# The end of the attention and the first FFN unit in one sequence per engine

### What does this kernel compute?

```python
def attention(h):                 # per batch, 16 heads of 32, chunks of 64 rows
    q, k, v = heads(h @ Wq.T + bq), heads(h @ Wk.T + bk), heads(h @ Wv.T + bv)
    g = sigmoid(heads(h @ Wg.T + bg))
    q, k = elu(rope(q)) + 1, elu(rope(k)) + 1
    for each chunk i:
        S += k_i.T @ v_i; Z += k_i.sum()
        out_i = g_i * (q_i @ S) / (q_i @ Z + 1e-6)
    return out @ Wo.T + bo
def ffn(h):
    topw, topi = top_k(softmax(h @ Wr), 4); topw /= topw.sum()
    shared = (silu(h @ Wsg) * (h @ Wsu)) @ Wsd * sigmoid(h @ Wse)      # 1408 wide
    slot = position of the token in its expert's list, dropped from 64 on
    ye = (silu(xe @ Wg[e]) * (xe @ Wu[e])) @ Wd[e]                     # 352 wide
    return shared + sum over the token's experts of topw * ye
sa, ca, ga, sb, cb, gb = split(silu(c) @ wmod)    # ga, gb kept at least 0.25 from zero
x = x + ga * attention(layernorm(x) * (1 + ca) + sa)
out = x + gb * ffn(layernorm(x) * (1 + cb) + sb)
```

### What does the change do?

The last three steps of the attention are no longer steps of the loop body. Each engine gets a `tail` in which their pieces stand in one list with pieces of FFN unit 0: gate and up of chunks 0 and 1 and the gate of chunk 2, with what ScalarE and VectorE do for them. Some transposes go to other PSUM banks. The first shared weights are loaded and split within step (7, 1), which also takes on the states of the last tile. The buffer `xhat` is gone (its norm is worked out in place), and the first tokens of the FFN lie elsewhere in the area. In the FFN, expert matrices are loaded later (the second pair's behind the reading of the slot numbers), and the routing's pieces stand at other places in units 0 to 2.

```diff
-STATIC_TAIL = [(7, 0), (7, 1), (8, 0)]
-def run_steps(eng, step, prepare=lambda part: None, begin_ffn=lambda part: None):
+LAST = (7, 1)
+def last_step(j, b):
+    return isinstance(j, int) and (j, b) == LAST
+def run_steps(eng, step, tail, prepare=lambda part: None):
     with eng.Fori(*LOOP_J) as j:
         step(j, 0)
         step(j, 1)
-    for j, b in STATIC_TAIL:
-        step(j, b)
-    begin_ffn(0)
-    step(8, 1)
-    begin_ffn(1)
-    step(9, 0)
-    begin_ffn(2)
+    step(7, 0)
+    step(*LAST)
+    tail()
...
-        self.ws = [cut(c * cols, cols).rearrange("p (s n) -> p s n", s=2) for c in range(GROUP)]
-        self.hT = [self.token_view(cut(GROUP * cols, SUB * 2 * D)), None]
-        used = GROUP * cols + SUB * 2 * D
+        tokens = SUB * 2 * D
+        at = lambda c: c * cols + (tokens if c else 0)
+        self.ws = [cut(at(c), cols).rearrange("p (s n) -> p s n", s=2) for c in range(GROUP)]
+        self.hT = [self.token_view(cut(cols, tokens)), None]
+        used = GROUP * cols + tokens
...
+    def gate_silu(self, act, q, r):
+        act.wait_ge(self.gate_mm, q + 1)
+        if q:
+            act.wait_ge(self.gu_done, q)
+        self.nc.scalar.activation(self.sil[:], self.pair[r][0][:], ACT.Silu).then_inc(self.sil_done, 1)
+    def mid_high(self, act, q, r):
+        act.wait_ge(self.gu_done, q + 1)
+        self.nc.scalar.copy(self.guT[r][:, 0], self.gu).then_inc(self.gu_hi, 1)
+    def mid_mult(self, dve, q, r):
+        dve.wait_ge(self.up_mm, q + 1)
+        dve.wait_ge(self.sil_done, q + 1)
+        if q:
+            dve.wait_ge(self.gu_hi, q)
+            dve.wait_ge(self.gu_lo, q)
+        self.nc.vector.tensor_tensor(self.gu, self.sil[:], self.pair[r][1][:], ALU.mult).then_inc(self.gu_done, 1)
+    def mid_low(self, dve, q, r):
+        dve.wait_ge(self.gu_hi, q + 1)
+        self.nc.vector.tensor_tensor(self.guT[r][:, 1], self.gu, raw(self.guT[r][:, 0]), ALU.subtract)\
+            .then_inc(self.gu_lo, 1)
...
+                    if last_step(j, b):
+                        sp.wait_ge(xhat_done, NT)
+                        shared.load_gu(sp, 0)
...
-                def begin_ffn(part):
-                    if part == 0:
-                        sp.wait_ge(g_mm, NT)
-                        sp.wait_ge(h2T_out, 16 * B * SUB)
-                        shared.load_gu(sp, 0)
-                        shared.load_tokens(sp, 0)
-                    elif part == 1:
-                        shared.load_gu(sp, 1)
-                        shared.load_down(sp, 0)
-                    else:
-                        shared.load_gu(sp, 2)
-                        shared.load_down(sp, 1)
-                run_steps(sp, step, prepare, begin_ffn)
+                def tail():
+                    sp.wait_ge(v_mm, NT)
+                    sp.wait_ge(h2T_out, 16 * B * SUB)
+                    shared.load_tokens(sp, 0)
+                    sp.wait_ge(hT_mm, NT)
+                    shared.load_down(sp, 0)
+                    store_x2(8, 0)
+                    shared.load_gu(sp, 1)
+                    load_xres(8, 0)
+                    store_h2(8, 0)
+                    shared.load_gu(sp, 2)
+                    store_h2T(8, 0)
+                    shared.load_down(sp, 1)
+                    store_x2(8, 1)
+                    store_h2(8, 1)
+                    store_x2(9, 0)
+                    store_h2T(8, 1)
+                    store_h2(9, 0)
+                    shared.load_down(sp, 2)
+                    store_h2T(9, 0)
+                run_steps(sp, step, tail, prepare)
...
+                def tail():
+                    block_diagonal(8, 0, 0)
+                    block_diagonal(8, 0, 1)
+                    scaled_bias(8, 0)
+                    scaled_bias(8, 1)
+                    root2(8, 0)
+                    root2(8, 1)
...
+                    if last_step(j, b):
+                        act.wait_ge(k_mm, NT)
+                        shared.gu_high(act, 0, 0)
...
+                def tail():
+                    act.wait_ge(qT_mm, NT)
+                    qT_copy(8, 0, bank[1])
+                    oT_high(8, 0)
+                    h2T_high(8, 0, bank[2])
+                    shared.down_high(act, 0, 0)
+                    act.wait_ge(q_mm, NT)
+                    shared.gu_high(act, 1, 1)
+                    shared.gate_silu(act, 0, 0)
+                    oT_high(8, 1)
+                    h2T_high(8, 1, bank[3])
+                    act.wait_ge(g_mm, NT)
+                    shared.mid_high(act, 0, 0)
+                    shared.gu_high(act, 2, 2)
+                    shared.gate_silu(act, 1, 1)
+                    h2T_high(9, 0, bank[3])
+                    shared.mid_high(act, 1, 1)
+                    shared.down_high(act, 1, 1)
...
-                    wait_tile(dve, h_done, j, b, -1)
+                    wait_tile(dve, hT_mm, j, b, 0)
                     dve.wait_ge(mod_ready, copies_before["ca"] + 4)
-                    nc.vector.scalar_tensor_tensor(xhat[:], xin[bn], mv1[bn][:, 0:1], mod["ca1"][:, bn, :],
+                    nc.vector.scalar_tensor_tensor(h_buf[bn], xin[bn], mv1[bn][:, 0:1], mod["ca1"][:, bn, :],
                                                    ALU.subtract, ALU.mult).then_inc(xhat_done, 1)
                     wait_tile(dve, xhat_done, j, b, -2)
                     wait_tile(dve, rs1_done, j, b, -2)
-                    wait_tile(dve, hT_mm, j, b, 0)
-                    nc.vector.scalar_tensor_tensor(h_buf[bn], xhat[:], rs1[bn][:, 1:2], mod["sa"][:, bn, :],
+                    nc.vector.scalar_tensor_tensor(h_buf[bn], h_buf[bn], rs1[bn][:, 1:2], mod["sa"][:, bn, :],
                                                    ALU.mult, ALU.add).then_inc(h_done, 1)
...
+                    if last_step(j, b):
+                        shared.gu_low(dve, 0, 0)
...
+                    if last_step(j, b):
+                        running_state(8, 0, 0)
                     if real(j, b, 0):
                         features(j, b, "q")
+                    if last_step(j, b):
+                        running_state(8, 0, 1)
...
+                def tail():
+                    oT_low(8, 0)
+                    h2T_low(8, 0, bank[2])
+                    shared.down_low(dve, 0, 0)
+                    shared.gu_low(dve, 1, 1)
+                    output(8, 0)
+                    residual(8, 0)
+                    oT_low(8, 1)
+                    norm2(8, 0)
+                    shared.mid_mult(dve, 0, 0)
+                    logits_copy(8, 0)
+                    shared.mid_low(dve, 0, 0)
+                    h2T_low(8, 1, bank[3])
+                    residual(8, 1)
+                    shared.gu_low(dve, 2, 2)
+                    norm2(8, 1)
+                    logits_copy(8, 1)
+                    shared.mid_mult(dve, 1, 1)
+                    h2T_low(9, 0, bank[3])
+                    shared.mid_low(dve, 1, 1)
+                    shared.down_low(dve, 1, 1)
+                    logits_copy(9, 0)
...
+                    if last_step(j, b):
+                        chunk_states(8, 0, 0)
                     if real(j, b, 0):
                         g_project(j, b)
+                    if last_step(j, b):
+                        chunk_states(8, 0, 1)
                     if real(j, b, 1):
+                        wait_tile(pe, logits_done, j, b, 3)
                         numerators(j, b)
-                def begin_ffn(part):
-                    if part == 1:
-                        pe.wait_ge(shared.wgu_lo, 1)
-                        pe.wait_ge(shared.hT_in[0], 16)
-                        pe.wait_ge(q_out, NT)
-                        shared.multiply(0, 0)
-                        pe.wait_ge(g_out, NT)
-                        shared.multiply(1, 0)
-                run_steps(pe, step, prepare, begin_ffn)
+                def tail():
+                    def gate_up(which, c):
+                        pe.wait_ge(shared.wgu_lo, c + 1)
+                        shared.multiply(which, c)
+                    pe.wait_ge(shared.hT_in[0], 16)
+                    pe.wait_ge(q_out, NT)
+                    gate_up(0, 0)
+                    pe.wait_ge(g_out, NT)
+                    qT_turn(8, 0, bank[1])
+                    oT_turn(8, 0)
+                    h2T_turn(8, 0, bank[2])
+                    numerators(8, 0)
+                    pe.wait_ge(h2T_lo, NT - 2)
+                    o_project(8, 0)
+                    gate_up(1, 0)
+                    oT_turn(8, 1)
+                    router(8, 0)
+                    pe.wait_ge(proj_done, NT - 1)
+                    o_project(8, 1)
+                    pe.wait_ge(oT_lo, NT)
+                    h2T_turn(8, 1, bank[3])
+                    pe.wait_ge(state_done, 4 * NT)
+                    gate_up(0, 1)
+                    router(8, 1)
+                    gate_up(1, 1)
+                    h2T_turn(9, 0, bank[3])
+                    pe.wait_ge(shared.sil_done, 1)
```

(158 more changed lines are left out.)

### Where does the old version spend its time?

One profiled execution on the slowest core, in us unless ns is written; L12 is line 12 of the kernel. 1 busy time (PEld: TensorE's weight loads), 2 busy tenths in 40 slices (PEclk: granted clock), 3 DMA queues, 4 the chain that ended last, 5 costly groups with the idle time before them and its releaser, 6 DMA issues.

```text
span 946.9 us, 12129 instructions
## 1 busy us (share of the span) xinstructions
PE 876.4 (93%) x4416; PEld 639.2 (68%) x4416; DVE 531.4 (56%) x893; ACT 202.3 (21%) x349; POOL 238.7 (25%) x221
## 2 busy tenths in 40 slices
PE   4579899999999999688999999999999999999996
PEld 1256677777777778566777576677577676666674
DVE  3867999899999987646652232222233222232357
ACT  2221222222222222124111221211222111121110
POOL 0112554444445544300001212222120231121100
PEclk9789999999999999877999999999999999999998
DMA  8800222122221211549237877887786894892574
GB/s 299 290 28 1 89 92 78 66 66 72 72 88 67 89 56 56 178 152 403 94 90 258 301 226 252 269 277 250 249 275 233 296 312 168 294 288 73 176 248 178
DMA packets 65131, 166.82 MB, mean 176 GB/s; under 512 B 12352, under 2 KB 12992, under 8 KB 64448
## 3 DMA queue, kind: packets, MB, share of 16 engines
q1 hardware_dynamic: 51328, 121.94, 36.6%
q10 hardware_dynamic: 8640, 31.46, 9.0%
q0 software_dynamic: 5120, 12.85, 5.7%
HBM read 140.25 MB, written 25.97 MB: 176 GB/s over the span
## 4 chain that ended last, share of the span: by engine, by line
PE 49%; DVE 4%; ACT 1%; issue 1%; DMA 1%; ACTq 0%; DVEq 0%
PE psum L99 34%; PE psum L1643 8%; PE psum L1663 5%; PE psum L1629 1%; DVE acc L1400 1%; DMA rows<-in_ws 1%; PE psum L1651 1%; DVE rows L1369 0%; ACT area L1275 0%; DVE area L1374 0%; DVE acc L1394 0%; DVE acc L1386 0%; DVE top_i L1439 0%; DVE wx_dn L1450 0%; DVE acc L1382 0%
## 5 line engine op out<-in xcount | busy, mean ns | idle before, releaser
L99 PE MATMUL psum<-area 128*128 128x512 f32 x1056 | 258.2, 400 | 8.7 <-DVE area L1374 6.8
L99 PEld LDWEIGHTS psum<-area 128*128 128x128 f32 x1056 | 198.7, 192 | 64.5 <-issue 23.8
L99 PE MATMUL psum<-area,hT 128*128 128x512 f32 x768 | 198.3, 407 | 11.6 <-DVE hT L711 10.7
L99 PEld LDWEIGHTS psum<-area,hT 128*128 128x128 f32 x768 | 142.3, 192 | 47.3 <-DVE hT L711 13.9
L99 PE MATMUL psum<-tokens,area 128*128 128x512 f32 x528 | 127.6, 395 | 0.4 <-DVE acc L1382 0.4
L1242 POOL DMA_INDIRECT x_scratch<-ye,row_of_slot x32 | 45.8, 1430 | 313.1 <-DVE ye L1416 220.6
L99 PEld LDWEIGHTS psum<-tokens,area 128*128 128x128 f32 x528 | 97.4, 188 | 25.1 <-issue 5.7
L1369 DVE TENSOR_TENSOR rows<-sil,psum 128x512 f32<-128x512 f32 x44 | 30.2, 687 | 132.5 <-PE psum L99 126.2
L416 POOL TENSOR_TENSOR scratch<-scratch,sin_t 128x512 f32<-128x512 f32 x32 | 53.1, 1660 | 112.4 <-DVE scratch L638 98.5
L1643 PE MATMUL psum<-wx_gu,xs 128*64 128x352 f32 x512 | 79.3, 462 | 0.0
L1386 DVE SCALAR_TENSOR_TENSOR acc<-psum,sig,acc 128x512 f32<-128x512 f32 x48 | 35.6, 749 | 48.2 <-PE psum L99 48.2
(11 more groups left out here) (147 smaller groups left out, 1010.8 us busy)
## 6 DMA issues: line engine op xcount, KB each, us to landing
wx_gu<-in_wg_x SPq DMA_DIRECT2D x32, 704.0 KB, 7.1
wx_gu<-in_wu_x SPq DMA_DIRECT2D x32, 704.0 KB, 9.2
wx_dn<-in_wd_x SPq DMA_DIRECT2D x32, 512.0 KB, 5.2
tokens<-h2T_scratch ACTq DMA_DIRECT2D x6, 2048.0 KB, 9.9
area<-h2T_scratch ACTq DMA_DIRECT2D x6, 2048.0 KB, 9.8
h2T_scratch<-h2T SPq DMA_DIRECT2D x16, 512.0 KB, 2.9
scratch<-in_wmod SPq DMA_DIRECT2D x6, 1024.0 KB, 6.1
wx_dn<-in_wd_x SPq DMA_DIRECT2D x32, 192.0 KB, 6.2
```

The source lines that it names most:

```text
L99: last = nc.tensor.matmul(out, l, r, start=start and n == 0, stop=stop and n == len(passes) - 1)
```

### What were the times without the change?

| what | value |
|---|---|
| time, median of 3 runs | 948.89 us (948.68 to 949.92) |
| profiled execution: its time, its span | 948.81 us, 946.9 us |
| PE busy | 876.4 us, 93% |
| DVE busy | 531.4 us, 56% |
| ACT busy, POOL busy | 202.3 us, 238.7 us |
| mean granted TensorE clock | 0.966 |

### What was predicted before the run?

TensorE's waits for VectorE and its lower clock between attention and FFN unit 1 were taken to bound the gain: 16.9 + 11.5 = 28 us, 60% kept as 17 us; 948.9 - 17 = 932 us, range 922 to 942.

### Faster or slower?

The kernel now needs 1.6% less time.

The changed kernel took 933.96 us (median of 4 runs, 932.15 to 936.53) against 949.21 us for the kernel before in the same comparison: 15.25 us less, ratio 0.9837 with a 95% interval of 0.9818 to 0.9856. The predicted time was 932 us, in a range of 922 to 942.

What follows compares the result with a forecast made beforehand.

Steps and rivals of the forecast that it cites:

- What bounds the stretch: From the last full projection's end to unit 1's first matmul, 71.75 us: TensorE waits for VectorE; at most 28 us returns.
- 16.9 us of waiting: TensorE's idle time in the 71.75 us between the last full projection and FFN unit 1, put down to waiting for VectorE.
- 11.5 us of clock: Busy TensorE time in the same 71.75 us that would go at full clock: about 54.81 x 0.21, mean granted clock 0.79.
- the 4.1 us: Part of TensorE's idle time in that stretch: waiting for VectorE's low halves of the FFN activations and weights.
- That the clock is a cost of its own: In that stretch, TensorE's mean granted clock of 0.79 costs about 11.5 us of busy time, besides 16.9 us idle.
- 60% of 28 us: Share of the stretch's 16.9 + 11.5 us expected to be recovered: 17 us, giving 932 us.
- VectorE's serial chain: End of attention, numerators over residual and norm to router: stays serial, one reason for keeping only 60% of 28 us.
- The gather: Token rows gathered at 497.79 us: later slots and the second pair's matrices queued ahead may cost 0 to 3 us.
- The way to the other side: In-order streams stall on each other, the gather stops expert products: 28 us unrecovered, 6 us added, 955 us; slower 0.04.

### Why was the prediction right, and where its split was not?

The main cause is the weaving. With the five gate and up products of unit 0 put behind the last router, and all else as changed, the kernel took 945.0 us instead of 933.96: 11.0 of the 15.25 us come from placing those products between the pieces of the last three attention tiles, where TensorE's waits are 3.5 us with them and 13.0 us without. The kernel before already had two of the five between its last two steps, so the 11.0 us price the whole weaving and not only what the change added to it. The other 4.2 us stay without the weaving. The order of the FFN's transfers alone, changed in the kernel before, was worth 2.9 us (946.3 us). The early state update and the earlier first weights were not tried by themselves, so how the rest divides among them is open.

**What bounds the stretch.** The prediction said that between the last full projection and unit 1 TensorE waits for VectorE and runs at a lower clock, so that 71.75 us could shrink by at most 16.9 us of waiting and 11.5 us of clock. This held. The stretch fell by 18.4 us to 53.3 us; with the two longest remaining waits taken away it was 46.8 us, at a granted clock of 1.00. One reading was off: the 4.1 us that it put down to VectorE's low halves of activations and weights are those of the activations, and the longest of these waits (3.6 us) was held up by a transfer. ScalarE stood 3.9 us waiting for the third down matrix, issued behind four expert matrices, and VectorE followed ScalarE; with the transfers in the new order ScalarE no longer waited for it and the 4.1 us fell to 1.8.

**That the clock is a cost of its own.** This held, with a limit that the prediction did not see. In the kernel before, 49 matmuls that nobody reads, put into the waits, raised the granted clock of the stretch from 0.79 to 0.95 and made the kernel 3.75 us faster, though they are work added. TensorE's real work became by estimate 9.3 us shorter, but 5.6 us of that turned into waiting, for VectorE and, behind it, for the same down matrix (ScalarE still waited 3.5 us for it). In the old order the 11.5 us of clock were therefore not to be had by fillers; with needed work in the waits the busy time did fall by 11.6 us. In the kernel before, 128x512 matmuls followed each other every 0.43 us where the granted clock was 0.50 (391.5 to 395.0 us) and every 0.234 us where it was 1.00 (412.9 to 418.5 us). These are its two levels, 1.2 and 2.4 GHz, and a share between them is a mixture. The Trainium skill ("TensorE: Matmul & The Clock Gate", Part 1) says that the throttled state is the default and that activity releases it; by that rule useless matmuls should raise the clock as useful ones do, and the run with the 49 agrees, 0.95 against 0.79.

**The sum, and the step that failed.** The prediction kept 60% of 28 us, 17 us, against 15.25 measured. The size was right within 2 us, but its split of what would stay was not. The 60% was a judgement and not a sum, so that it came this close is in part luck: turning two pairs of items round in the lists, which the prediction did not look at, moved the gain from 15.25 to 23.3 us. It expected VectorE's serial chain, from numerators over residual and norm to the router, to keep the rest. Within the attention's end that chain left 3.5 us of waits (1.7 for the output, 1.1 for the norm, 0.7 in two small ones), and the clock there was 1.00. The rest sat behind the last router, in two waits that are matters of order and not of that chain. One was 3.42 us at the end of the attention block, where all engines meet: SyncE's list had the load of a down matrix, which waited 3.0 us for VectorE, ahead of the store of the last transposed tile, and the block ends only when that store has landed. The other was 3.14 us ahead of unit 1: VectorE searched the experts' indices (2.7 us) ahead of two evictions that TensorE needed. With both orders turned round the kernel took 925.94 us, 8.0 less; its trace shows 4.9 us less waiting and 3.2 us less for the matmuls behind the waits. The meeting point was there to be seen, as the old kernel already waited 1.9 us at it. The wait for the evictions was only 0.4 us in the old kernel and had to be read from the order of VectorE's list.

**The gather.** Moving the slots behind one more product and queueing 2.8 MB of expert matrices ahead of the gather was priced at 0 to 3 us. It cost nothing that can be seen: TensorE turns the gathered rows 10.5 us after the gather begins (9.2 before), without a wait, and in the run with both waits taken away unit 1 to the end took 494.0 us, as long as before (493.7).

**The way to the other side** (each list stalling on the next one's late item, 955 us) did not come. The lists do stall on one another, but TensorE's idle time in the stretch is 10.1 us, in six waits, against 16.9 before.

### What carries over to other kernels?

At a seam between two phases, put needed work of the next phase between the serial pieces of the last one, and price a wait at more than its length: here 4.9 us of waiting removed brought 3.2 us more through the clock. Filling a wait with useless matmuls raised the clock as well, but 5.6 of some 9.3 us turned into waiting, since other engines and a transfer set the pace. A wait that ends on one engine may have its cause further back, so follow it: here from TensorE over VectorE and ScalarE to a load issued behind larger ones. After weaving, look for the waits that remain where engines meet: what stands ahead of the last store in the transfer list, and what a busy engine does ahead of an eviction that TensorE needs.

### What was not expected of the hardware?

Extra matmuls made a kernel faster: 11.5 us of them at the full clock, and the time fell by 3.75 us. A single wait slowed what came after it: behind 3.42 us idle the next 48 matmuls took 12.96 us; with that wait cut to 0.56 us they took 11.41 us.
